# Score products of attention 0 on a head's own rows, in pairs of row groups

### What is the reference?

```python
x = x + 0.5 * _L0_ffn_ref(_layernorm(x), ...)
x = x + _L0_attn_ref(_layernorm(x), ...)
...
q = jnp.concatenate([q_c, _apply_rope(q_e, cos, sin)], axis=-1)
k = jnp.concatenate([k_c, _apply_rope(k_e, cos, sin)], axis=-1)
scores = jnp.einsum('bhqd,bhkd->bhqk', q, k) * scale
scores = jnp.where(causal[None, None], scores, -jnp.inf)
att = jax.nn.softmax(scores, axis=-1)
y = jnp.einsum('bhqk,bhkd->bhqd', att, v)
y = y.transpose(0, 2, 1, 3).reshape(b, t, c)
return y @ Wc
```

### Which lines change?

Queries are no longer copied and masked for each head. Each score product reads only the head's rows (24 for MX, 32 for S) of both operands. Two heads go one after the other into two banks, and the products of the causal mask follow the pair. DVE takes the maxima of both banks in one instruction (320 in place of 640). The query tiles qn_a and qn_b have two buffers. The placing of the banks and the waits on them follow the pairs, and three semaphores give way to one. The cut between the unrolled and the looped steps moves, and the constant masks go.

```diff
-            qT_m = sb("qT_m", [P, 2, 4, GW], F32R, s)
+            yeT = sb("yeT", [P, 2, 4, GW], F32R, s)
             vq = sb("vq", [P, TILES, 3 * 9 + 32], F32, s)
             oT = sb("oT", [P, GW], F32, s)
-            qn_b = sb("qn_b", [P, GW], F32R, s)
-            qT_b1 = sb("qT_b1", [P, 2, GW], F32R, s)
+            qn_b = sb("qn_b", [P, 2, GW], F32R, s)
+            qn_a1 = sb("qn_a1", [P, GW], F32R, s)
...
-        qT_b = [[xT_lo[:, hd * GW:(hd + 1) * GW] for hd in range(4)], [qT_b1[:, 0, :], qT_b1[:, 1, :], qT_b2[:, 0, :], qT_b2[:, 1, :]]]
+        qn_a = (qn_a0, qn_a1)
...
-                    add(start - 10, "TQ", g)
-                    add(start - 7 if g else base, "TK", g)
+                    add(start - 7 if g else base - 1, "TQ", g)
+                    add(start - 7 + 0.01 if g else base - 0.99, "TK", g)
                     done = before[g]
-                    add(start - 6, "MASK", "TQ", g, 0)
-                    add(start - 5, "MASK", "TQ", g, 1)
                     for t in range(GT):
                         width = g * GT + t + 1
-                        for hd in range(4):
-                            for c in range(g + 1):
-                                k0, k1 = width * c // (g + 1) * P, width * (c + 1) // (g + 1) * P
-                                add(m_at(done), "MX", g, t, hd, c, k0, k1, item)
+                        for c in range(g + 1):
+                            k0, k1 = width * c // (g + 1) * P, width * (c + 1) // (g + 1) * P
+                            for pair in range(2):
+                                add(m_at(done), "MX", g, t, pair, c, k0, k1, item)
                                 item += 1
-                                done += (k1 - k0) / P / 4
+                                done += (k1 - k0) / P / 2
...
-                    add(tb + 1.5, "MASK", "TB", g, 0)
-                    add(tb + 2.5, "MASK", "TB", g, 1)
...
-            placed, users = [], []
+            placed, last, cursor, quad = [], [None] * 4, 0, 0
+            of = lambda step: "T" if step[2] in ("TQ", "TK") else step[2]
             for step in steps:
-                if step[2] in ("TQ", "TK", "MX", "TB", "TO", "YT", "WC", "P1", "P2", "P3", "P4"):
-                    placed.append((step, len(users) % 4, users[-4] if len(users) > 3 else None))
-                    users.append(step)
+                if step[0] > quad * BLOCKS + ALIGN:
+                    cursor, quad = 0, quad + 1
+                if step[2] == "MX":
+                    cursor += cursor % 2
+                    bank = cursor % 4
+                    pair = [last[bank], last[bank + 1]]
+                    same = None not in pair and of(pair[0]) == of(pair[1])
+                    placed.append((step, bank, [max(pair, key=steps.index)] if same else pair))
+                    last[bank] = last[bank + 1] = step
+                    cursor += 2
+                elif step[2] in ("TQ", "TK", "TB", "TO", "YT", "WC", "P1", "P2", "P3", "P4"):
+                    bank = cursor % 4
+                    placed.append((step, bank, [last[bank]]))
+                    last[bank] = step
+                    cursor += 1
                 else:
-                    placed.append((step, None, None))
+                    placed.append((step, None, []))
...
-        MXS, SS = 160, 160
+        MXS, SS = 80, 160
...
+            if kind == "MX" and args[1] == args[2] == args[3] == 0:
+                wait_apart(pe, tqk_done, 8 * quad + 2 * args[0] + 2, pe_turn)
...
-                g, t, hd, c, k0, k1, item = args
-                if t == hd == c == 0:
-                    pe.wait_ge(qm_done, 8 * quad + 2 * g + 2)
-                    pe.wait_ge(tqk_done, 8 * quad + 2 * g + 2)
-                o = ps[:, bank, 0:k1 - k0]
+                g, t, pair, c, k0, k1, item = args
+                pe.sem_inc(pe_turn, 1)
+                w = k1 - k0
                 diag = k1 == (g * GT + t + 1) * P
-                last = nc.tensor.matmul(o, qT_m[:, g % 2, hd, t * P:(t + 1) * P], kT_m[:, k0:k1], start=True, stop=not diag)
+                for i in range(2):
+                    rows = slice(32 * (2 * pair + i), 32 * (2 * pair + i) + QUAD_K)
+                    last = nc.tensor.matmul(ps[:, bank + i, 0:w], qn_a[g % 2][rows, t * P:(t + 1) * P], kT_m[rows, k0:k1], start=True, stop=not diag)
                 if diag:
-                    last = nc.tensor.matmul(o[:, k1 - k0 - P:], cmaskT[:], identb[:], start=False, stop=True)
+                    for i in range(2):
+                        last = nc.tensor.matmul(ps[:, bank + i, w - P:w], cmaskT[:], identb[:], start=False, stop=True)
                 last.then_inc(mx_ps, 1)
...
-                    pe.wait_ge(bm_done, 8 * quad + 2 * g + 2)
+                    pe.wait_ge(tb_done, 4 * quad + g + 1)
                 if kt == 4 * g and half == 0:
                     pe.wait_ge(kts_done, 4 * quad + g + 1)
-                for hd in (2 * half, 2 * half + 1):
-                    i = 4 * u + hd
-                    keys, queries = kT_s[:, kt * P:(kt + 1) * P], qT_b[g % 2][hd]
-                    pe.wait_ge(exp0_done, SS * quad + (i - 2 if i > 2 else 0) + CREDIT)
-                    diag = kt >= 4 * g
-                    last = nc.tensor.matmul(ps[:, 4 + i % 3, jd * P:], keys, queries[:, jd * P:], start=True, stop=not diag)
-                    if diag:
-                        last = nc.tensor.matmul(ps[:, 4 + i % 3, jd * P:(jd + 1) * P], identb[:], cmaskT[:], start=False, stop=True)
-                    last.then_inc(s0_ps, 1)
+                i0 = 4 * u + 2 * half
+                wait_apart(pe, exp0_done, SS * quad + (i0 - 1 if i0 > 1 else 0) + CREDIT, pe_turn)
+                diag = kt >= 4 * g
+                for i, hd in ((i0, 2 * half), (i0 + 1, 2 * half + 1)):
+                    rows = slice(32 * hd, 32 * hd + HR)
+                    o = nc.tensor.matmul(ps[:, 4 + i % 3, jd * P:], kT_s[rows, kt * P:(kt + 1) * P], qn_b[rows, g % 2, jd * P:], start=True, stop=not diag)
+                    if not diag:
+                        o.then_inc(s0_ps, 1)
+                if diag:
+                    for i in (i0, i0 + 1):
+                        nc.tensor.matmul(ps[:, 4 + i % 3, jd * P:(jd + 1) * P], identb[:], cmaskT[:], start=False, stop=True).then_inc(s0_ps, 1)
...
-                    if not first or g:
-                        act.wait_ge(qm_done, 8 * quad + 2 * g)
-                    nc.scalar.activation(qn_a[:], ps[:, bank, :], ACT.Copy).then_inc(tqk_done, 1)
+                    nc.scalar.activation(qn_a[g % 2][:], ps[:, bank, :], ACT.Copy).then_inc(tqk_done, 1)
...
-                g, t, hd, c, k0, k1, item = args
+                g, t, pair, c, k0, k1, item = args
                 dve.wait_ge(mx_ps, MXS * quad + item + 1)
-                nc.vector.tensor_reduce(out=mx0[:, g % 2, t, hd, c:c + 1], in_=ps[:, bank, 0:k1 - k0], axis=AX.X, op=ALU.max).then_inc(mx_done, 1)
+                nc.vector.tensor_reduce(out=mx0[:, g % 2, t, 2 * pair:2 * pair + 2, c:c + 1], in_=ps[:, bank:bank + 2, 0:k1 - k0], axis=AX.X, op=ALU.max).then_inc(mx_done, 1)
...
-            elif kind == "MASK":
-                of, g, pair = args
-                loaded, moved, src = (tqk_done, qm_done, qn_a[:]) if of == "TQ" else (tb_done, bm_done, qn_b[:])
-                if not pair:
-                    wait_apart(pool, loaded, 8 * quad + 2 * g + 1 if of == "TQ" else 4 * quad + g + 1, pool_turn)
-                for hd in (2 * pair, 2 * pair + 1):
-                    o = qT_m[:, g % 2, hd, :] if of == "TQ" else qT_b[g % 2][hd]
-                    mask = headmask[:, 0 if of == "TQ" else 1, hd:hd + 1]
-                    last = nc.gpsimd.tensor_scalar(o, src, mask, 0.0, ALU.mult, ALU.add)
-                    last.then_inc(mask_step if hd % 2 == 0 else moved, 1)
```

More of the change, by code:

```diff
@@ L89, in program @@
             lgT = sb("lgT", [P, GW], F32, s)
-        with ExitStack() as s:
-            qT_b2 = sb("qT_b2", [P, 2, GW], F32R, s)
         sb("region_yl", [P, 2 * GW])
@@ L100, in program @@
         with ExitStack() as s:
-            qn_a = sb("qn_a", [P, GW], F32R, s)
+            qn_a0 = sb("qn_a0", [P, GW], F32R, s)
         sb("region_cwpad", [P, GW])
@@ L129, in program @@
         one = sb("one", [P, 1])
-        headmask = sb("headmask", [P, 2, 4])
         A_SIZE, B_SIZE, C_SIZE = 16384, 15360, 8448
@@ L270, in program @@
         y1t_ps = sem("y1t_ps")
-        mask_step = sem("mask_step")
-        qm_done = sem("qm_done")
-        bm_done = sem("bm_done")
+        pe_turn = sem("pe_turn")
         raw_done = sem("raw_done")
@@ L1030, in program @@
         LAG = 76
+        ALIGN, CUT = LAG - 0.5, LAG + 7
         def a0_steps():
@@ L1045, in a0_steps @@
                     tb = end + 4
-                    build = max(tb - 2 * BLOCKS, base - 56 + 4 * g) if g < 3 else base + 12
+                    build = max(tb - 2 * BLOCKS, base - 52 + 4 * g) if g < 3 else base + 12
                     add(build, "RAW", g)
```

(53 more changed lines are left out.)

### What does the profiler show before the change?

The page is one execution under the profiler, slowest core; times in us unless marked ns, Lnnn a source line. Parts: engine busy times, 40 slices in busy tenths (PEclk is TensorE's granted clock), DMA queues, the critical chain, the costliest instruction groups (busy, mean ns, idle before and its releaser), DMA issues.

```text
span 1617.0 us, 25550 instructions
## 1 busy us (share of the span) xinstructions
PE 1465.1 (91%) x7612; PEld 1032.7 (64%) x7612; DVE 1140.1 (71%) x2429; ACT 965.1 (60%) x1647; POOL 374.1 (23%) x470
## 2 busy tenths in 40 slices
PE   4999996999999999999989999878988799878887
PEld 3787774555555555555557787666766588766666
DVE  6567776976766767677327778778787677867765
ACT  3678862166666666666768888644543355444454
POOL 7000003223132130310000002844443000034444
PEclk9999997999999999999989999989998799999999
DMA  6111100000000000000003111122221100022222
GB/s 190 37 40 53 40 27 1 1 1 2 1 3 1 1 3 1 1 1 1 1 28 125 47 52 40 66 79 78 104 80 59 39 13 19 28 79 80 104 79 79
DMA packets 23949, 68.08 MB, mean 42 GB/s; under 512 B 2592, under 2 KB 13088, under 8 KB 19552
## 3 DMA queue, kind: packets, MB, share of 16 engines
q1 hardware_dynamic: 23120, 66.67, 11.9%
q10 hardware_dynamic: 720, 0.04, 0.0%
HBM read 65.26 MB, written 1.44 MB: 41 GB/s over the span
## 4 chain that ended last, share of the span: by engine, by line
PE 68%; DVE 18%; ACT 6%; issue 6%; POOL 1%; DVEq 0%; DMA 0%; ACTq 0%; POOLq 0%
PE ps L457 12%; PE ps L458 11%; PE ps L459 11%; PE ps L1199 9%; PE ps L1177 9%; PE ps L1157 9%; DVE hs L936 3%; DVE mx L1307 2%; ACT hs_hi L880 2%; DVE xn L433 1%; PE ps L1574 1%; DVE hs_lo L912 1%; PE ps L1201 1%; PE ps L1179 1%; DVE nt L419 1%
## 5 line engine op out<-in xcount | busy, mean ns | idle before, releaser
L1307 DVE TENSOR_REDUCE mx<-ps 128x1 f32<-128x512 f32 (+3 forms) x640 | 352.5, 605 | 136.2 <-PE ps L1177 84.5
L1287 ACT ACTIVATE prob<-ps 128x512 f32<-128x512 f32 (+3 forms) x640 | 304.1, 535 | 152.4 <-PE ps L1199 75.4
L1177 PE MATMUL ps<-kT_m,qT_m 128*128 128x512 f32 (+3 forms) x640 | 231.2, 429 | 4.5 <-POOL qT_m L1365 1.9
L724 ACT ACTIVATE h<-ps,b1T 128x512 f32<-128x512 f32 x256 | 165.7, 682 | 74.6 <-PE ps L459 65.0
L735 DVE TENSOR_TENSOR h_lo<-h,h_hi 128x1024 fp32r<-128x1024 f32 x128 | 158.8, 1242 | 46.1 <-ACT h_hi L729 45.9
L1177 PEld LDWEIGHTS ps<-kT_m,qT_m 128*128 128x128 f32 x640 | 117.7, 197 | 111.6 <-DVE mx L1307 89.0
L912 DVE TENSOR_TENSOR hs_lo<-hs,hs_hi 128x512 fp32r<-128x512 f32 x136 | 121.3, 892 | 86.5 <-ACT hs_hi L880 85.5
L834 POOL TENSOR_TENSOR sgw<-sg,cwb1a 128x512 f32<-128x512 f32 x64 | 87.6, 1372 | 302.0 <-ACT sg L898 300.1
L1157 PE MATMUL ps<-prob,vq 128*32 128x512 f32 (+3 forms) x1280 | 149.9, 541 | 0.0
L880 ACT ACTIVATE hs_hi<-hs 128x512 fp32r<-128x512 f32 x136 | 85.7, 630 | 102.9 <-DVE hs L936 95.3
L729 ACT ACTIVATE h_hi<-h 128x1024 fp32r<-128x1024 f32 x128 | 135.8, 1061 | 6.3
(11 more groups left out here) (231 smaller groups left out, 2933.2 us busy)
## 6 DMA issues: line engine op xcount, KB each, us to landing
cwb<-cwd SPq DMA_DIRECT2D x32, 512.0 KB, 3.5
cwb1a<-cwd SPq DMA_DIRECT2D x16, 1024.0 KB, 4.7
cwb1b<-cwd SPq DMA_DIRECT2D x16, 1024.0 KB, 4.7
wraw<-in_W SPq DMA_DIRECT2D x16, 256.0 KB, 3.3
m1raw<-in_m SPq DMA_DIRECT2D x1, 3264.0 KB, 11.8
tabq<-in_rope SPq DMA_DIRECT2D x8, 256.0 KB, 3.1
tabk<-in_rope SPq DMA_DIRECT2D x4, 512.0 KB, 4.3
a0raw<-in_a0down SPq DMA_DIRECT2D x1, 1536.0 KB, 11.1
```

What stands on the lines that cost most here:

```text
L724: nc.scalar.activation(h[:, c, :], ps[:, c, :], ACT.Gelu, bias=b1T[:, e * CH + c:e * CH + c + 1]).then_inc(h_done, 1)
L1177: last = nc.tensor.matmul(o, qT_m[:, g % 2, hd, t * P:(t + 1) * P], kT_m[:, k0:k1], start=True, stop=not diag)
L1287: nc.scalar.activation(prob[:, (u % 2) * 4 + hd, jd * P:], ps[:, 4 + i % 3, jd * P:], ACT.Exp, scale=SCALE0).then_inc(exp0_done, 1)
L1307: nc.vector.tensor_reduce(out=mx0[:, g % 2, t, hd, c:c + 1], in_=ps[:, bank, 0:k1 - k0], axis=AX.X, op=ALU.max).then_inc(mx_done, 1)
```

### What were the times without the change?

| what | value |
|---|---|
| time, median of 3 runs (lowest to highest) | 1618.7 us (1618.18 to 1625.79) |
| the profiled execution's own time | 1618.77 us |
| its span | 1617.0 us |
| TensorE matmul busy | 1465.1 us (91%) |
| VectorE (DVE) busy | 1140.1 us (71%) |
| ScalarE (ACT) busy | 965.1 us (60%) |
| GpSimd (POOL) busy | 374.1 us (23%) |
| maxima L1307, DVE | 352.5 us in 640 instructions |
| exponentials L1287, ACT | 304.1 us in 640 instructions |

### What was expected?

TensorE was taken to bound attention 0 through its score products: overlap saves at most 124 us, 100 after the stage's start and end, less 30 given back, about 70 saved. Predicted 1548 us, 8 in 10 between 1508 and 1594.

### What happened to the run time?

The kernel now needs 15.3% more time.

The changed kernel took 1871.7 us (median of 4 runs, 1859.41 to 1876.98), against 1621.0 us for the kernel before (4 runs, 1618.18 to 1625.79): a ratio of 1.153, 95% interval 1.146 to 1.160. It is 251 us slower. The profiled execution took 1867.75 us, its span is 1866.0 us.

What follows compares the result with a forecast made beforehand.

Steps and rivals of the forecast that it cites:

- What bounds the stage: Attention 0, 350 to 750 us: TensorE, busy 393 of 400 us, bounds it; the chain runs through its score products, 291 us.
- At a clock of 0.99: TensorE's granted clock from 350 to 750 us, read from the kernel before; no term allowed for a change.
- A pair falls from 0.47 to about 0.27 us: Score products of two heads in attention 0 overlap on different row groups, saving at most 124 of 291 us.
- The values block as a model for the overlap: Row groups overlap like L1157's four column groups: eight passes in 1.00 us, where a single L1199 pass takes 0.23.
- I give back 30 us: Taken off the saving for TensorE's waits for two score or maxima banks at once, short starvation and extra semaphore instructions.
- Some 48 us: DVE in attention 0: joint maximum saves one fixed cost near 150 ns a pair, over 320 reductions, keeping DVE off the path.
- POOL's masks were off the path: POOL's masking of the copies in the kernel before was not on the path; no saving was counted for it.
- The strongest way to a slower kernel: Row groups don't overlap: pairs stay at 0.47 us, waits and semaphores add about 25 us, for 1644 us; slower had 0.07.

### Why was the prediction wrong?

The prediction was 1548 us, faster by over 0.5% with a chance of 0.88; the kernel took 1871.7 us against 1621.0. The main cause is TensorE's clock: with the new products, which contract 24 or 32 rows, everything that TensorE does in the busy part of attention 0 runs at a granted clock of 0.53, where with the old ones over 128 rows it was 0.99.

- **What bounds the stage** was right: the prediction named TensorE, which was busy 393 of 400 us, and the chain of waits ran through it.
- **"At a clock of 0.99" was carried over to the new kernel without a word.** This is the step that failed. The prediction read this clock from the kernel before, and not one term of its sum allowed for a change of it. With only the rows of the products cut, and order, waits and masks of the old kernel kept, the clock in the stretch from 350 to 750 us was 0.52 with TensorE busy 398 of 400 us, and the kernel took 2028.7 us. With the pairs kept and all 128 rows back, it was 0.98 and 1704.2 us. With every score product on one row group, so that nothing overlaps, it was 0.50 and 2100.5 us. So it is neither the pairs' waits nor gaps left by the overlap; the few rows bring the clock down, together with whatever always comes with them. The changes between few rows and all come with them too; but when only the exponentials' products had few rows, there were some 570 such changes in the 400 us, more than the 394 of the changed kernel, and the clock was still 0.94, so they alone don't do it. What the clock costs is clearest on work that the change leaves alone: a block of eight values products went from 1.00 to 1.86 us, and its line from 138 to 242 us of the chain.
- The Trainium skill, "TensorE: Matmul & The Clock Gate", section "What's actually happening", ties the clock to how busy TensorE has recently been. By that rule, read with the profile's busy time, an engine busy 398 of 400 us should have kept 2.4 GHz; it stood at a granted clock of 0.52, and the measurement decides.
- **"A pair falls from 0.47 to about 0.27 us"**: two score products of a pair, put on different row groups, were to overlap. They do, and completely: at the full clock a pair right behind another pair holds the chain for 0.22 us. But behind products of another shape it holds it for 0.43 us, so there it saves 0.04 us and not 0.20, and this is how most pairs stand in the changed kernel. What comes behind the pair pays as well: two mask products take 0.22 us where they took 2 x 0.07, and with few rows for the exponentials' products alone, a maxima product over all rows took 0.43 us behind a pair in place of 0.23. At the half clock a pair behind another shape takes 0.72 us. "TensorEngine Tiling (Array Packing)" of the Trainium skill, section "Key Properties", says that a change of tiling mode drains the engine; the 0.43 us behind another shape, against 0.22 behind the same, agree with it.
- **The values block as a model for the overlap** (the prediction took its eight passes in 1.00 us, against 0.23 for a single product) took what four column groups do within one long block and gave it to a pair of short products, between which the shape mostly changes.
- **"I give back 30 us"** for TensorE's waits for two banks at once: the mechanism was right and the size wrong. With pairs over all rows, at a clock of 0.98, the kernel took 1704.2 us, 81 us over the one before: 42 us for the maxima's pairs (1665.8 us with these alone) and the rest for the exponentials'. This takes in the new order of steps, the placing of the banks and the added semaphore instructions, which no run parts from the waits. The chain holds whole joint reductions of 0.97 us and whole exponentials of 0.61 us, each with 0.14 us until TensorE starts. Two slots of two banks buffer less than four single ones, and of three banks a pair needs two at once.
- **"Some 48 us" saved on DVE** by the joint maximum was right (1224 ns for a joint reduction beside 2 x 685) and worth nothing, as DVE wasn't the bound. That POOL's masks were off the path fits all runs, with and without them: the chain of the kernel with pairs over all rows has its long waits on DVE and ACT. No two runs differ in the masks alone.
- **The strongest way to a slower kernel** that the prediction named was row groups that don't overlap, for 1644 us. They do overlap. The real one, the clock, wasn't named.

The loss by parts (248 us against the kernel before beside the experiments, 251 us in the first comparison): 42 us for the pairs of the maxima, 38 us more for those of the exponentials, and the other 1871.7 - 1704.2 = 168 us when these pairs go from all rows to their own and POOL's masked copies go: the lost clock and the changes of shape, less the overlap. How these three divide the 168 us stays open; no run had few rows at a steady full clock. That the clock is the largest is read from the values products: they are the same in both kernels, and their line alone holds 104 us more of the chain.

### What carries over to other kernels?

Before a product is cut to fewer rows, ask what keeps TensorE at 2.4 GHz: a stage that is bound by it can lose more on everything else that it does than the cut saves, and the profile's busy share doesn't warn (with few rows in the old order TensorE was busy 398 of 400 us at a clock of 0.52). Count the changes between products on few rows and on all, about 0.20 us each here: a pair of products on few rows took 0.22 us behind its like and 0.43 us behind another shape, so it gains little between mask and values products. That long runs of one shape would pay at this clock is not shown. And a joint wait for several banks takes slack out of an engine that works in order: the pairs and all that came with them, still over all rows, cost 81 us here.

### What did the runs show of the hardware?

- Two score products of 512 columns on different row groups hold the chain at the full clock for 0.22 us right behind another such pair, as long as one product over all rows (0.23 us), and for 0.42 to 0.43 us behind products of another shape. A product over all rows right behind such a pair takes 0.43 us.
- With the exponentials' products alone on few rows the clock was 0.94 from 350 to 750 us, beside the maxima's products over all rows, and 0.50 from 900 to 950 us, without them.
- Added work cost little: two products over all rows before each pair of maxima products held 224 us of the chain and made the changed kernel only 24 us slower. The clock rose from 0.53 to 0.79 and the values products' line fell from 242 to 173 us; some of the added work also filled waits.
